# Node stage as products of stored sums and x with 256-column weights, its loads moved into the source-block pass, and the q parts stored from three buffers

## What was changed

The node stage no longer has its two weights applied one after the other with a norm between. Phase one prepares `mx` (twice the centring matrix, and that times cW0), `wm` (W2 times half of mx) and `bm` (the bias row b2 likewise), each 256 columns wide. A block's centred row and its product with cW0 then come out together: one product of the turned sums with `wm` and one of x, loaded turned, with `mx`, both into the same 256 columns of PSUM; the norm's factor is applied to both halves afterwards. The 13 groups are unrolled, with two banks of each kind and three groups in flight. The sums are divided and scaled as they are stored in phase two, with one more VectorE operation for each source block. The degrees' roots, the store of `dinv_dram`, the load of the first x groups and the small products for the batch norm move to phase two; the store of the degrees at the end of phase one goes away. The first loads of `at_dram` are issued during the node stage. In phase one the attributes load first, their sums of squares go to ScalarE, and the q parts are stored from three buffers with semaphores of their own, two groups later than p and q.

```diff
                 def sp_1(sp):
 
+                    sp.dma_start(attr_f, t["attr_t"]).then_inc(S["attr_in"], 16)
                     for to, of in ((src_i, t["src_t"]), (dst_i, t["dst_t"]), (samp_i[:], t["samp"])):
                         sp.dma_start(to, of).then_inc(S["src_in"], 16)
-                    sp.dma_start(attr_f, t["attr_t"]).then_inc(S["attr_in"], 16)
                     for to, of in consts:
                         sp.dma_start(to, of).then_inc(S["const_in"], 16)
...
-                        put(sp, S["p_done"], g + 1)
-                        sp.dma_start(pq_dram[0, rows, :].rearrange("(b p) d -> p b d", p=P), pst[u][:, 0:w, :]).then_inc(proj_out[u], 16)
-                        put(sp, S["q_done"], g + 1)
-                        sp.dma_start(pq_dram[1, rows, :].rearrange("(b p) d -> p b d", p=P), qst[u][:, 0:w, :]).then_inc(proj_out[u], 16)
-                        put(sp, S["low"], 2 * g + 2)
-                        sp.dma_start(q3_dram[:, 4 * g:4 * g + w, :, :], q3st[u][:, 0:w, :, :]).then_inc(proj_out[u], 16)
+                    for i in range(15):
+                        if i < 13:
+                            w, u, rows = in_group[i], i % 2, slice(i * 512, i * 512 + in_group[i] * P)
+                            put(sp, S["p_done"], i + 1)
+                            sp.dma_start(pq_dram[0, rows, :].rearrange("(b p) d -> p b d", p=P), pst[u][:, 0:w, :]).then_inc(proj_out[u], 16)
+                            put(sp, S["q_done"], i + 1)
+                            sp.dma_start(pq_dram[1, rows, :].rearrange("(b p) d -> p b d", p=P), qst[u][:, 0:w, :]).then_inc(proj_out[u], 16)
+                        if i >= 2:
+                            g, w = i - 2, in_group[i - 2]
+                            put(sp, S["low"], 2 * g + 2)
+                            sp.dma_start(q3_dram[:, 4 * g:4 * g + w, :, :], q3st[g % 3][:, 0:w, :, :]).then_inc(q3_out[g % 3], 16)
 
                     def step(s, m, par, bkt, h_, a_, y_, st_):
 
...
                     sp.wait_ge(S["t_read"], B + 1)
-                    sp.dma_start(deg_dram.rearrange("a (b p) -> p (a b)", p=P), deg_all[:], allow_slow_non_contiguous=True).then_inc(S["deg_out"], 16)
-                    sp.wait_ge(S["deg_out"], 16)
...
+                    field(0, 0, src_b)
+                    field(1, 2, src_i)
...
+                    for k, (c, of) in enumerate(((0, attr_f[:, 0, :]), (2, attr_f[:, 1, :]))):
+                        act.wait_ge(S["fields_done"], 6 + k)
+                        nc.scalar.activation(squares, of, ACT.Square, accum_out=a2[:, c:c + 1]).then_inc(S["fields_done"], 1)
+                    act.wait_ge(S["fields_done"], SQUARED - 1)
+                    act.wait_ge(S["ints_done"], CROSSED)
+                    nc.scalar.activation(squares, attr_p, ACT.Copy, accum_out=a2[:, 1:2]).then_inc(S["fields_done"], 1)
+                    act.wait_ge(S["fields_done"], SQUARED)
...
+                            if g >= 3:
+                                act.wait_ge(q3_out[g % 3], 16 * (g // 3))
+                            nc.scalar.activation(q3st[g % 3][:, 0:w, 0, :], qst[u][:, 0:w, :], ACT.Copy).then_inc(S["hi"], 1)
...
-                    dve.wait_ge(S["fields_done"], 6)
-                    for j, (x_, y_) in enumerate(((0, 0), (0, 1), (1, 1))):
-                        link(V.tensor_tensor(attr_p, attr_f[:, x_, :], attr_f[:, y_, :], ALU.mult))
-                        link(V.tensor_reduce(out=a2[:, j:j + 1], in_=attr_p, op=ALU.add, axis=AX))
-                    V.memset(dummy[:], 0.0).then_inc(S["dve_start"], 1)
...
                         quarter(0, k)
+                    put(sp, S["dinv_made"], 1)
+                    sp.dma_start(dinv_dram.rearrange("a (b p) -> p (a b)", p=P), dinv_col[:], allow_slow_non_contiguous=True).then_inc(S["dinv_out"], 16)
+                    for u in range(3):
+                        sp.dma_start(fl(xg[u][:]), t["xT"][:, u * 512:(u + 1) * 512]).then_inc(S["x_in"], 16)
...
+                    link(V.tensor_scalar(c_col[:], mom[:, :, 0], 1.0, None, ALU.add))
+                    link(V.reciprocal(r_col[:], c_col[:]))
+                    link(V.tensor_tensor(c_col[:], r_col[:], mom[:, :, 0], ALU.mult))
+                    dve.wait_ge(S["root_b"], 1)
+                    newton(link, dinv_col[:], deg_all[:], dc1[:])
+                    V.memset(dummy2[:], 0.0).then_inc(S["dinv_made"], 1)
+                    qa, qb, qc = bt[0:3]
...
                         dve.wait_ge(S["sum_done"], b * 13 + 13)
                         to = s_all[:, b:b + 1, 0:D] if isinstance(b, int) else s_all[:, bass.ds(b, 1), 0:D]
-                        V.tensor_reduce(out=to.rearrange("p a d -> p (a d)"), in_=pSum[u][:, 0:3 * D].rearrange("p (m d) -> p d m", m=3), op=ALU.add, axis=AX).then_inc(S["sum_taken"], 1)
+                        share = r_col[:, b:b + 1] if isinstance(b, int) else r_col[:, bass.ds(b, 1)]
+                        V.tensor_reduce(out=s_raw[:], in_=pSum[u][:, 0:3 * D].rearrange("p (m d) -> p d m", m=3), op=ALU.add, axis=AX).then_inc(S["sum_taken"], 1)
+                        dve.wait_ge(S["sum_taken"], b + 1)
+                        V.scalar_tensor_tensor(out=to.rearrange("p a d -> p (a d)"), in0=s_raw[:], scalar=share, in1=alpha[:], op0=ALU.mult, op1=ALU.mult)
...
-                sp.dma_start(dinv_dram.rearrange("a (b p) -> (a b) p", p=P), dr[1][:]).then_inc(S["dinv_out"], 16)
+                sp.dma_start(x_rest[:, 0:5 * 512], t["xT"][:, 3 * 512:8 * 512]).then_inc(S["x_rest0"], 16)
+                sp.dma_start(x_rest[:, 5 * 512:ROWS - 1536], t["xT"][:, 8 * 512:ROWS]).then_inc(S["x_rest1"], 16)
                 sp.wait_ge(S["dinv_out"], 16)
...
+                def chunk(i, j, w):
+                    sp.dma_start(ring[i][:, 0:w, :, :].rearrange("p k b d -> p k (b d)"), at_dram[bass.ds(j * 4, w), :, 7 * i:7 * i + 7, :].rearrange("k p b d -> p k (b d)")).then_inc(a_in[i], 16)
+                for i in (4, 5, 6):
+                    chunk(i, 0, 4)
+                put(sp, S["s_turned"], 13)
+                for i in range(4):
+                    chunk(i, 0, 4)
...
+                def turn(j):
...
+                    for m in range(group_of[j]):
+                        last = nc.tensor.transpose(pa[u][:, m * P:(m + 1) * P], s_all[:, 4 * j + m, 0:D], ident_f[:])
                     last.then_inc(S["s_turned"], 1)
...
+                def mixes(j):
+                    u = j % 2
+                    if j in (3, 8):
+                        pe.wait_ge(S["x_rest0" if j == 3 else "x_rest1"], 16)
+                    if j >= 2:
...
                     pe.wait_ge(S["s_copied"], j + 1)
...
+                    for m in range(group_of[j]):
+                        to = in_bank[u][m // 2][:, (m % 2) * 2 * D:(m % 2 + 1) * 2 * D]
+                        x_b = xg[j][:, m, :] if j < 3 else x_rest[:, (j - 3) * 512 + m * P:(j - 3) * 512 + (m + 1) * P]
+                        nc.tensor.matmul(to, sT[u][:, m * P:(m + 1) * P], wm[:], start=True, stop=False)
+                        last = nc.tensor.matmul(to, x_b, mx[:], start=False, stop=True)
                     last.then_inc(S["s_made"], 1)
...
+                for s in range(15):
+                    if s < 13:
+                        u = s % 2
+                        act.wait_ge(S["cg_taken"], s + 1)
+                        if s >= 1:
+                            act.wait_ge(S["c_squared"], s)
+                        for m in range(group_of[s]):
+                            last = nc.scalar.activation(tsq[:, m, :], cg[u][:, m, 0:D], ACT.Square, accum_out=ssq[u][:, m:m + 1])
+                        last.then_inc(S["c_squared"], 1)
+                    if 0 <= s - 1 < 13:
+                        act.wait_ge(S["ln_ask"], s)
+                        nc.scalar.activation(sm[3][:], sm[2][:], ACT.Sqrt).then_inc(S["ln_root"], 1)
+                    if 0 <= s - 2:
+                        j, nb = s - 2, group_of[s - 2]
+                        act.wait_ge(S["g_res"], j + 1)
+                        nc.scalar.activation(g3[0][:, 4 * j:4 * j + nb, 1, :], gb[:, 0:nb, :], ACT.Copy).then_inc(S["g_mid"], 1)
+                    if s + 2 < 13:
+                        kept(s + 2)
+                    if 0 <= s - 1 < 13:
+                        j, nb, u = s - 1, group_of[s - 1], (s - 1) % 2
+                        act.wait_ge(S["ga_made"], j + 1)
+                        nc.scalar.activation(g3[0][:, 4 * j:4 * j + nb, 0, :], ga[:, 0:nb, :], ACT.Copy).then_inc(S["g_hi"], 1)
+                        for m in range(nb):
+                            last = nc.scalar.activation(x1[:, 4 * j + m, :], cg[u][:, m, 0:D], ACT.Copy, scale=sm[4][:, m:m + 1])
+                        last.then_inc(S["x1_made"], 1)
...
+                def taken(j):
+                    u = j % 2
                     dve.wait_ge(S["s_made"], j + 1)
...
+                    if j >= 2:
+                        dve.wait_ge(S["x1_made"], j - 1)
+                    for m in range(group_of[j]):
```

(139 more changed lines are left out.)

173 lines of the change are left out of this document (57 added, 116 removed).

## The computation

```python
h = concatenate([x[row], x[col], edge_attr]) @ W1 + b1        # one row for each edge
h = relu((h - mean(h, 0)) * rsqrt(var(h, 0) + eps) * gamma + beta)
sums = segment_sum(h @ W2 + b2, row); counts = segment_sum(1, row)
x1 = layernorm(x + (sums / (counts + 1) + x))                 # the node stage
def conv(h, W, b): return segment_sum((h @ W)[src] * norm, dst) + b   # norm = dinv[src] * dinv[dst]
h = relu(conv(x1, cW0, b0)); h = relu(conv(h, cW1, b1)); out = layernorm(x1 + conv(h, cW2, b2))
```

## The kernel as it stood

| what | before |
|---|---|
| median of three runs | 4249.36 us |
| the profiled execution, and its span | 4244.67 us, 4243.2 us |
| PE, VectorE (DVE), ScalarE (ACT) busy over the span | 89%, 66%, 29% |
| sums of squares and cross products of the edge attributes, on the chain | 125.00 to 139.31 us |
| stretch from the second barrier to the first product of a convolution | 2824 to 3028 us |
| PE busy and granted PE clock in 2863 to 2950 us | 39.90 of 87.00 us, 0.52 |
| DVE busy in 2863 to 2950 us | 74.61 of 87.00 us |
| a DVE operation of the node stage on 128x512 f32 | 0.66 us mean, 0.70 us on the chain |
| a PE transpose of four fp32 blocks in the node stage, on the chain | 1.10 us |
| groups of 13 in phase two: DVE idle while it waits for ACT (ring_raw<-ph,x) | 207.7 us in all |

### Profiler output for the unedited kernel

The page is one execution under the profiler, slowest core; times in us unless marked ns, Lnnn a source line. Parts: engine busy times, 40 slices in busy tenths (PEclk is TensorE's granted clock), DMA queues, the critical chain, the costliest instruction groups (busy, mean ns, idle before and its releaser), DMA issues.

```text
span 4243.2 us, 98090 instructions
## 1 busy us (share of the span) xinstructions
PE 3771.9 (89%) x39213; PEld 2618.3 (62%) x39213; DVE 2796.8 (66%) x4158; ACT 1247.6 (29%) x2294; POOL 538.2 (13%) x396
## 2 busy tenths in 40 slices
PE   3398888888889599999999999964699999999998
PEld 3266656666566488888888888853344444444444
DVE  5899999999999388887888888868411111111112
ACT  3133333333333255554555455531000000000000
POOL 0034545444444100000000000000000000000000
PEclk7699999999999799999999999985799999999999
DMA  5122222222223533333333334330466656656664
GB/s 188 56 82 78 84 89 78 82 78 90 83 79 105 126 132 124 130 125 121 131 124 131 114 131 131 125 114 0 139 194 197 198 190 198 199 167 226 207 207 138
DMA packets 411083, 550.87 MB, mean 130 GB/s; under 512 B 181958, under 2 KB 347562, under 8 KB 404074
## 3 DMA queue, kind: packets, MB, share of 16 engines
q1 hardware_dynamic: 404234, 540.96, 40.0%
q10 hardware_dynamic: 6624, 6.42, 0.4%
HBM read 437.76 MB, written 109.56 MB: 129 GB/s over the span
## 4 chain that ended last, share of the span: by engine, by line
PE 63%; DVE 25%; issue 8%; DMA 2%; SPq 1%; ACT 1%; DVEq 1%; POOL 0%; ACTq 0%; POOLq 0%
PE py L1525 27%; PE ph L1264 9%; PE ph L1266 9%; PE pSum L1280 9%; DVE prod_raw L1063 7%; DVE ring_raw L1034 7%; PE ph L1260 3%; PE pY L827 1%; DVE q L1118 1%; DVE q L1113 1%; DMA q_dram<-q3st 1%; PE pbk L867 1%; DMA deg_dram<-deg_all 1%; PE pg L1513 1%; DVE rank L1136 1%
## 5 line engine op out<-in xcount | busy, mean ns | idle before, releaser
L1525 PE MATMUL py<-ring_raw,p 128*128 128x512 bf16 (+1 forms) x3822 | 784.3, 367 | 11.2 <-DMA ring_raw<-at_dram 9.3
L1264 PE MATMUL ph<-p,prod_raw 128*128 (+1 forms) x7056 | 780.4, 219 | 5.1 <-issue 5.1
L1266 PE MATMUL ph<-q,prod_raw 128*128 128x128 bf16 x7056 | 780.7, 220 | 0.0
L1525 PEld LDWEIGHTS py<-ring_raw,p 128*128 128x128 bf16 x3822 | 362.3, 98 | 424.7 <-issue 12.3
L1314 ACT ACTIVATE x<-ph 128x512 bf16<-128x512 f32 x588 | 352.1, 599 | 674.7 <-PE ph L1266 674.7
L1386 DVE SCALAR_TENSOR_TENSOR ring_raw<-ph,x 128x512 f32<-128x512 f32 x588 | 404.9, 689 | 210.1 <-ACT x L1314 207.7
L1260 PE MATMUL ph<-wvb,x 128*128 128x128 bf16 x2352 | 515.4, 219 | 17.1 <-DVE prod_raw L1374 17.1
L1264 PEld LDWEIGHTS ph<-p,prod_raw 128*128 128x128 bf16 x7056 | 493.7, 98 | 44.7 <-issue 5.6
L827 PE MATMUL pY<-p,ring_raw 128*128 128x384 bf16 x2401 | 499.4, 330 | 1.9 <-POOL ring_raw L766 1.9
L1280 PE MATMUL pSum<-x,ring_raw 128*128 128x384 bf16 x2401 | 499.1, 327 | 0.3 <-DVE x L1391 0.3
L1266 PEld LDWEIGHTS ph<-q,prod_raw 128*128 128x128 bf16 x7056 | 495.2, 98 | 0.0
(11 more groups left out here) (262 smaller groups left out, 4545.2 us busy)
## 6 DMA issues: line engine op xcount, KB each, us to landing
ring_raw<-at_dram SPq DMA_DIRECT2D x252, 896.0 KB, 4.8
prod_raw<-lrow_dram SPq DMA_DIRECT2D x147, 768.0 KB, 4.2
at_dram<-ring_raw SPq DMA_DIRECT2D x49, 1568.0 KB, 5.6
prod_raw<-lrow_dram SPq DMA_DIRECT2D x49, 832.0 KB, 4.4
arow_dram<-x SPq DMA_DIRECT2D x147, 73.5 KB
x<-arow_dram SPq DMA_DIRECT2D x147, 54.0 KB
x<-pq_dram SPq DMA_DIRECT2D x49, 128.0 KB, 2.2
q<-q_dram SPq DMA_DIRECT2D x1, 4704.0 KB, 25.6
```

What stands on the lines that cost most here:

```text
L1264: nc.tensor.matmul(bank[:, k * P:(k + 1) * P], T[q][:, 0, at:at + P], p_b[:, :, m3, :].rearrange("p a d -> p (a d)"), start=False, stop=False)
L1266: last = nc.tensor.matmul(bank[:, k * P:(k + 1) * P], T[q][:, 1, at:at + P], q3[:, c, m3, :], start=False, stop=m3 == 2)
L1525: last = nc.tensor.matmul(py[par][:, 0:w], g3[c % 2][:, 7 * i + m, k, :], ring[i][:, 0:w // P, m, :], start=i == m == k == 0, stop=i == m ...
```

## Timing with the edit

Faster: a run takes 3.7% less time than it did.

The kernel now takes 4090.09 us, the median of four runs (4089.52 to 4092.08), against 4248.3 us before (four runs): a ratio of 0.9628, 95% interval 0.9615 to 0.9641. The profiled execution's span is 4088.2 us where it was 4243.2, so 155.0 us less; by the medians it is 158.2.

| stretch of the chain, from event to event | before | after | difference |
|---|---|---|---|
| start to the first wide product of the sort (prod_raw) | 141.49 | 96.39 | -45.1 |
| sort and build pass, to the start of its last row of pY products | 1255.46 | 1257.65 | +2.2 |
| to the first product of the source-block pass | 74.34 | 54.51 | -19.8 |
| source-block pass, to its last sums | 1349.34 | 1353.47 | +4.1 |
| node stage, to the first product of a convolution | 207.82 | 109.58 | -98.2 |

What follows compares the result with a forecast made beforehand. The prediction took the chain of waits through serial phases to bound the kernel, so cuts to it add: 27 + 14 + 5 - 3 + 6 - 5 + 109 = 153 us saved, giving 4096 us, range 4055 to 4125.

Steps and rivals of the forecast that it cites:

- Node stage: Node stage after the source pass: 13 groups of 6.5 us plus 10 us to fill and drain, 95 us, a gain of 109.
- the loop of VectorE and ScalarE: Node stage: the two engines' loop takes some 6.5 us for a group, of which VectorE's work is about 5 us.
- PE's part: Node stage: eight fp32 products of 256 columns take 8 us for a group at the lower clock, about 9 with transposes.
- Projections: Phase one: the 2.5 us wait for the q parts' landing goes, 3.8 us of alternation stays; eleven groups give 27 us.
- The attribute sums off the chain: Phase one: the attribute sums, 125.00 to 139.31 before, leave the chain of waits, a gain of 14 us.
- The earlier start: Start of phase one: loading the attributes first may give 5 us.
- The landing that came into the open: End of the projections: the last landing, no longer hidden, takes 3 us back.
- The end of phase one: Phase one to two: the 25.83 us store of degrees goes, about 20 us come back as a stall, 6 us remain.
- the stall: Source pass: the scattered dinv store, queued ahead of the second source block's loads, costs about 20 us.
- The added VectorE operation in the source pass: Source pass: one more operation of 0.3 us for each of 49 blocks, with PE the limit; 5 us lost.

## Looking back

### Why the prediction was right, and where its terms were off

The main cause of the measured gain is the node stage, 98.2 of the 155.0 us between the two chains. Each of its 13 groups costs 8.05 us in place of about 13.65, and the loads at its start and the wait for the first strip of at_dram at its end are gone (from the last sums to the first step of a group 25.0 us became 0.7, and 5 us at the end became none). The group is shorter because one PE step now gives both the centred row and its product with the convolution's weight, so that VectorE no longer does the means, the differences and the second round. VectorE's work on a group fell from 11.7 to 4.6 us; no run puts the old steps back alone, so this cause is read from the two traces. It is not shorter because several groups are in flight: with VectorE and ScalarE finishing each group before the next, the kernel took 4083.0 us, against 4086.0 for the changed kernel (its ratio times that chip's time of the kernel before), and a group 8.03 us in place of 8.05.

- Node stage, forecast 95 us and a gain of 109; measured 109.6 and 98.2. The mechanism was right and one size was off: the loop of VectorE and ScalarE was put at 6.5 us and measured 8.05. The step left out that there are two buffers for the centred rows, so that VectorE's next row waits until ScalarE has copied x1 out of one of them, 1.9 us in each of 11 groups. With a third buffer a group took 6.14 us and the kernel 4069.8 us, 16 us less. So three groups in flight, which the change also built, paid nothing with two buffers.
- PE's part, taken as 8 us for eight products of 256 columns at the lower clock: such a product is two instructions that together took 0.85 us at the lower and 0.43 us at the full clock, 6.8 and 3.4 us for eight. The granted clock was 0.81 over 81 us of the stage, where it had been 0.52 before. That the loop and not PE would set the pace at 6.5 us needed more than the lower clock, and the forecast gave no reason for it. PE ran ahead of VectorE and did not set the period of the groups, neither at 8.05 us nor, with the third buffer, at 6.14.
- Projections, forecast 27 us: from the third group to the thirteenth they took 38.1 us (49.65 to 87.7) where they had taken 63.3, so 25 us. With the q parts stored from two buffers again, right after p and q, the kernel took 4115.3 us, 29 us more. That VectorE and ScalarE alone would set the pace at 3.8 us was nearly so: the q parts' landing still stands on the chain in five places, some 3.2 us long, but the engines' work hides it almost in full. ScalarE waits 1.4 us for it in all, where VectorE had waited 37.5 us.
- The attribute sums off the chain, forecast 14 us: 16.5 us from the end of the projections to the sort's first wide product became 2.5, so 14.0.
- The earlier start, forecast 5 us: the third group's p tile was written at 49.65 in place of 57.74, 8 us. The store of the edge records is issued at 28.4 in place of 38.7 us; no run puts the order of the loads back alone. The landing that came into the open, forecast 3 us, took 1.6, and with it the last group took 2.2 us longer than before.
- The end of phase one, forecast 25.8 us gone and 20 back, 6 left: 19.8 us were gained before the first product of the pass, and 7.9 given back, 12 left. Both sizes were off. Some 6 of the 25.8 us had been covering other work that now stands alone; and the stall was 7.9 us, not 20. The forecast had PE wait for the next block's loads, and that mechanism failed: PE stopped between two matmuls of one group that have no wait between them, and of the late loads one was waited for, by VectorE, 0.7 us and after the halt. In four traces with the store in that place the halt was 5.4 to 7.9 us; with the store put behind the last block's loads alone it was gone, and 3.2 us of halts came up in the last block.
- The added VectorE operation in the source pass, forecast 5 us lost: about 1 us. The pass is 4.1 us longer with a halt of 7.9 us in it, but the pass before had two halts of 2.65 and 2.44 us that are not there now, which leaves 1.3 us. The 49 operations take 0.35 us each, 17 us in all; VectorE's idle time behind ScalarE's part of a group fell from 207.7 to 186.5 us over the pass, so most of them fell into time that was free.

The errors went both ways, 11 us too much for the node stage and 13 us too little elsewhere (44 forecast, 56.8 measured). That they cancel, so that the sum of 4096 lay so near 4090, is luck; the node stage as the largest term, and why it would shrink, were forecast on good grounds.

### What to carry to other kernels

When a stage is a chain through several engines, fold steps into the weights so that one product gives what two rounds gave, and then write the chain of one group down as the engines meet it, every reuse of a buffer included: the period is the longest loop through that list. Here a pipeline whose two buffers closed the loop took 8.05 us a group, no less than the serial order with 8.03, and a third buffer made it 6.14. A small store with one element in each descriptor is best kept out of a stretch in which an engine is the limit: what it costs, here halts of 3.2 to 7.9 us, is not known from the engines that wait for its data alone.

### What the runs showed of the hardware that was not expected

PE stopped while a transfer was under way that none of its instructions waits for. The store of dinv, 24.5 KB, landed 32.0 us after its issue, and with it in this place PE halted for 5.4 to 7.9 us in four traces; with the store moved, the halt was gone. Transfers in the kernel after, from 1405 to 1412 us:

```profile
DMA packets 4451, 0.09 MB, mean 13 GB/s; under 512 B 4429, under 2 KB 4429, under 8 KB 4451
q1 hardware_dynamic: 4451, 0.09, 208.5%
```

The queue was busy nearly throughout and moved 13 GB/s. The Trainium skill, page "DMA: Bandwidth & Descriptors", section "Rules for kernel authors", says that a store whose last dimension is not contiguous becomes one descriptor for each element; the trace agrees: the store has 6272 elements of 4 bytes, and 4429 packets of under 512 bytes lie in these 7 us. PE's halt lies between two matmuls of one group that have no wait between them. That PE was waiting for its next instructions is a possible reading, since the profile lists queues of the kind instruction among the DMA queues, but it is not shown, as no row names the releaser: between 1418 and 1427 us the trace has one packet of an instruction queue, in 1422 to 1425 us, and it doesn't say for which engine. The Trainium skill, page "Runtime: NRT & Kernel Launch", section "Instruction fetch mechanics", has each sequencer fetch its next page of instructions through a DMA queue of its own, at a cost that is mostly hidden; if the reading is right, it was not hidden here. Two shorter halts within a group of matmuls, 2.65 and 2.44 us in the kernel before, lie just after a new round of PE's loop has begun; no scattered store was under way there, so the store is not a condition of every such halt.

ScalarE's operations on one block cost far more than a quarter of those on four. In the node stage, by groups of instructions:

```profile
L1624 ACT ACTIVATE x<-g,sm 128x128 f32<-128x128 f32 x49 | 15.5, 386 | 0.0
L1608 ACT ACTIVATE tsq<-g 128x128 f32<-128x128 f32 x49 | 14.5, 297 | 25.7 <-DVE g L1695 25.7
L1608 ACT ACTIVATION_READ_ACCUMULATOR tsq<-g 128x1 f32 x49 | 9.1, 186 | 0.0
L1622 ACT ACTIVATE p<-ga 128x512 bf16<-128x512 f32 (+1 forms) x13 | 7.9, 605 | 27.8 <-DVE ga L1710 27.8
```

One copy of 512 columns takes 605 ns, a copy of 128 columns with a scale for each row 386 ns, and each square with a sum is followed by a reading of the accumulator, 186 ns. This is a part of why the alternation of the two engines is as long as it is.
